# Turning softmax reciprocals without TensorE: GpSimd block copies and a VectorE block transpose, heads in two bank halves

## What was changed

TensorE no longer turns the reciprocals and ScalarE no longer copies them. VectorE forms them as one value per row and head (`rec_one`, 8 columns). Two units after the product GpSimd moves them in 16 copies of 32 partitions by 2 columns, each waiting for the one before, into `rec_moved`. In the next burst, eight units later, VectorE makes `rec_rep` by a block transpose of a broadcast view and normalises the product of the burst before; GpSimd splits those heads two units after that. The heads alternate between the two halves of bank 6, so a product waits for the normalisation of the second product before it. For the last four products the delays are shorter, and for the very last one VectorE makes the 16 copies itself. The pieces of a burst are no longer divided around the transposes, and two pieces of the last output projection start two units later.

```diff
--- before.py
+++ after.py
@@ -94,7 +94,7 @@
             pieces += pieces_of((b + 1) * VH, V, run(at + 116, 4) + run(at + 121, 3, 3, 3))
             pieces += pieces_of((b + 1) * G + 1, KQZ, run(at + 130, 4, 4, 4, 5, 1))
         else:
-            pieces += pieces_of(b, OUT, run(at + 110, 3, 3) + run(at + 118, 3, 3) + run(at + 124, 2, 2) +
+            pieces += pieces_of(b, OUT, run(at + 110, 3, 3) + run(at + 118, 3, 3) + run(at + 126, 2) + run(at + 129, 1) +
                                 run(at + 131, 1, 1))
         if b:
             pieces += pieces_of(b - 1, OUT, [range(at + 69 + 4 * t, at + 72 + 4 * t) for t in range(NT)])
@@ -122,6 +122,7 @@
 HALF_BLOCKS = ROWS4 // 2 * HPG
 RSTD_AT = 61
 DIRECT = PRODUCTS_ALL - NP // 2
+PROMPT, LAST = PRODUCTS_ALL - NP // G, PRODUCTS_ALL - 1
 END_LOADS = UNITS - UPG + 10
 X_END = [UNITS - U + at for at in (10, 10, 106, 106, 117, 117, 125, 125)]
 
@@ -171,6 +172,22 @@
 
     n = (u - slot) // PAIR - 1
     return [n] if (u - slot) % PAIR == 0 and 0 <= n < PRODUCTS_ALL else []
+
+
+def moved_at(u):
+    return [n for n in product_at(2, u) if n < LAST]
+
+
+def normalised_at(u):
+
+    return ([n for n in product_at(PAIR, u) if n < PROMPT] + [n for n in product_at(4, u) if PROMPT <= n < LAST] +
+            [n for n in product_at(0, u) if n == LAST])
+
+
+def heads_split_at(u):
+
+    return ([n for n in product_at(PAIR + 2, u) if n < PROMPT] + [n for n in product_at(5, u) if PROMPT <= n < LAST] +
+            [n for n in product_at(1, u) if n == LAST])
 
 
 def unit(u):
@@ -229,6 +246,8 @@
         half_sum = sb("half_sum", [P, PAIR])
         nonzero = sb("nonzero", [P, PAIR])
         rec_sum = sb("rec_sum", [P, PAIR])
+        rec_one = sb("rec_one", [P, PAIR])
+        rec_moved = sb("rec_moved", [P, PAIR])
         rec_rep = sb("rec_rep", [P, PAIR, HD])
         row_sum = sb("row_sum", [P, 2, PAIR])
         row_stats = sb("row_stats", [P, 6 + 6 * NT])
@@ -240,7 +259,7 @@
         ps = ctx.enter_context(nc.psum_tensor("ps", [P, 8, HALF], F32))
         side_bank = ps[:, 7, :]
         x_end = [x_ln[:, 0, :], x_ln[:, 1, :], x_res[:, 0, :], x_res[:, 1, :]]
-        heads_out, rec_out = ps[:, 6, 0:2 * P], ps[:, 6, 2 * P:4 * P]
+        heads_out = [ps[:, 6, 0:2 * P], ps[:, 6, 2 * P:4 * P]]
 
 
         s_zero, s_ident = sem("ident_zeroed"), sem("ident_ready")
@@ -269,7 +288,7 @@
         s_turn = sem("probs_turned")
         s_copy = [sem("first_half_copied"), sem("second_half_copied")]
         s_rec, s_rstep = sem("rec_ready"), sem("rec_step")
-        s_rt, s_rc = sem("rec_turned"), sem("rec_copied")
+        s_moved, s_rt = sem("rec_moved_to_heads"), sem("rec_turned")
         s_pv1, s_pv = sem("first_chunks_read"), sem("heads_ready")
         s_norm, s_ohi, s_olo = sem("o_norm_ready"), sem("o_hi_ready"), sem("o_lo_ready")
         s_ost = sem("o_stored")
@@ -325,6 +344,12 @@
 
         def bank_of(n):
             return ps[:, 4 + n % 4, :] if n < len(BEFORE) else side_bank
+
+        def rec_moves():
+
+            one = rec_one[:].rearrange("p (t h) -> p t h", h=HPG)
+            moved = rec_moved[:].rearrange("p (t j) -> p t j", j=ROWS4)
+            return [(moved[h * HD:(h + 1) * HD, :, j], one[j * HD:(j + 1) * HD, :, h]) for h in range(HPG) for j in range(ROWS4)]
 
         block = ctx.enter_context(nc.Block())
 
@@ -545,7 +570,7 @@
                         store_y(n, x_of, i)
                     next_x(n, kind, x_of, i)
                     next_weights(n, kind, x_of, i)
-                for n in product_at(6, u):
+                for n in product_at(PAIR + 6, u):
                     if n < DIRECT:
                         store_heads(n)
                 for xb, t in stats_at(u + 3):
@@ -641,6 +666,22 @@
                 pool.wait_ge(s_hi, done + 1)
                 pool.tensor_tensor(lo, whole, hi.bitcast(F32), ALU.subtract).then_inc(s_lo, 1)
 
+            def move_rec(n):
+
+                moves = rec_moves()
+                pool.wait_ge(s_rec, n + 1)
+                if n:
+                    pool.wait_ge(s_rt, n)
+                    pool.wait_ge(s_olo, n)
+                else:
+                    pool.wait_ge(s_leaf, 3)
+                    pool.wait_ge(s_lo, splits_before(NUMBER["k", 1, 1]))
+                for k, (to, one) in enumerate(moves):
+                    if k:
+                        pool.wait_ge(s_moved, len(moves) * n + k)
+                    pool.tensor_copy(to, one).then_inc(s_moved, 1)
+                pool.wait_ge(s_moved, len(moves) * (n + 1))
+
             def tile_norm(xb, t):
 
                 tile = x_ln[:, t % 2, :] if xb else x0[:, t, :]
@@ -682,8 +723,10 @@
                 b, ub = divmod(u, U)
                 for n, kind, g, i in finished_at(u - 1):
                     split(n, kind, g, i)
-                for n in product_at(2, u):
+                for n in heads_split_at(u):
                     heads_split(n)
+                for n in moved_at(u):
+                    move_rec(n)
                 for w in units_of([u + ADJ_AHEAD]):
                     if w % U < UPG and w % HPG == 0:
                         sum_adj(w // U, w % U // HPG)
@@ -731,27 +774,20 @@
             def times_v(n):
 
                 g = n // 4
-                if n:
-                    pe.wait_ge(s_norm, n)
+                if n >= 2:
+                    pe.wait_ge(s_norm, n - 1)
                 pe.wait_ge(s_copy[0], PAIR * (n + 1))
                 pe.wait_ge(s_copy[1], PAIR * (n + 1))
                 if n % (NP // VH) == 0:
                     pe.wait_ge(s_evac, NUMBER["v", n // (NP // VH), NT // TPV - 1] + 1)
                 for c in range(MC):
                     for h in range(HPG):
-                        mm = pe.matmul(ps[h * HD:(h + 1) * HD, 6, 0:2 * P],
+                        mm = pe.matmul(heads_out[n % 2][h * HD:(h + 1) * HD, :],
                                        v_sb[:, g // 2 % VH, c, (g % 2) * P + h * HD:(g % 2) * P + (h + 1) * HD],
                                        probT[:, h, c, :], start=(c == 0), stop=(c == MC - 1))
                     if c == MC // 2 - 1:
                         mm.then_inc(s_pv1, 1)
                 mm.then_inc(s_pv, 1)
-
-            def turn_rec(n):
-                pe.wait_ge(s_rec, n + 1)
-                for j in range(2):
-                    mm = pe.transpose(rec_out[:, j * P:(j + 1) * P],
-                                      rec_rep[:, j * HPG:(j + 1) * HPG].rearrange("p h d -> p (h d)"), ident[:])
-                mm.then_inc(s_rt, 1)
 
             def piece(n, part, parts, kind, g, i):
 
@@ -862,13 +898,7 @@
                 for n in product_at(0, u):
                     times_v(n)
                 for n, part, parts, kind, g, i in parts_at(u):
-                    if kind == "z":
-                        piece(n, part, parts, kind, g, i)
-                for n in product_at(0, u):
-                    turn_rec(n)
-                for n, part, parts, kind, g, i in parts_at(u):
-                    if kind != "z":
-                        piece(n, part, parts, kind, g, i)
+                    piece(n, part, parts, kind, g, i)
 
 
         @block.scalar
@@ -909,12 +939,6 @@
                 else:
                     act.activation(whole, bank_of(n), ACT.Relu).then_inc(s_evac, 1)
 
-            def copy_rec(n):
-                act.wait_ge(s_rt, n + 1)
-                if n:
-                    act.wait_ge(s_olo, n)
-                act.copy(o_norm[:], rec_out).then_inc(s_rc, 1)
-
             def first_hi(j, kind, i):
 
                 act.wait_ge(s_ft, j + 1)
@@ -947,8 +971,6 @@
                         probs(w)
                 for w in units_of([u]):
                     copy_turned(w)
-                for n in product_at(0, u):
-                    copy_rec(n)
 
 
         @block.vector
@@ -992,8 +1014,22 @@
                 dve.scalar_tensor_tensor(nonzero[:], half_sum[:], 0.0, nonzero[:], ALU.not_equal, ALU.max
                                          ).then_inc(s_rstep, 1)
                 dve.wait_ge(s_rstep, n * 4 + 4)
-                dve.tensor_tensor(rec_rep[:], nonzero[:].unsqueeze(2).to_broadcast([P, PAIR, HD]),
-                                  rec_sum[:].unsqueeze(2).to_broadcast([P, PAIR, HD]), ALU.mult).then_inc(s_rec, 1)
+                dve.tensor_tensor(rec_one[:], nonzero[:], rec_sum[:], ALU.mult).then_inc(s_rec, 1)
+
+            def move_last_rec():
+
+                moves = rec_moves()
+                dve.wait_ge(s_rec, LAST + 1)
+                dve.wait_ge(s_rt, LAST)
+                for to, one in moves:
+                    dve.tensor_copy(to, one).then_inc(s_moved, 1)
+
+            def turn_rec(n):
+
+                dve.wait_ge(s_moved, len(rec_moves()) * (n + 1))
+                if n:
+                    dve.wait_ge(s_norm, n)
+                dve.transpose(rec_rep[:], rec_moved[:].unsqueeze(2).to_broadcast([P, PAIR, HD])).then_inc(s_rt, 1)
 
             def tile_stats(xb, t):
 
@@ -1035,8 +1071,11 @@
```

(13 more changed lines are left out.)

## The program it belongs to

```python
h = jnp.maximum(_layernorm(x, axis=-1), 0.0)          # x: (8, 1024, 512)
q = split_heads(h @ Wq.T)                              # 16 heads of 32
k = split_heads(h @ Wk.T)
v = split_heads(h @ Wv.T)
bias = (adj + adj)[:, None]
a = jnp.einsum('bhnd,bhmd->bhnm', q, k) * scale + bias
row_nonzero = jnp.any(a != 0, axis=-1, keepdims=True)
a = jnp.where(row_nonzero, a, -jnp.inf)
p = jax.nn.softmax(a, axis=-1)
p = jnp.where(jnp.isnan(p), 0.0, p)
o = jnp.einsum('bhnm,bhmd->bhnd', p, v)
o = o.transpose(0, 2, 1, 3).reshape(B, N, D)
y = x + o @ Wo.T
```

## The kernel as it stood

| what | value |
|---|---|
| time, median of 3 runs | 2718.32 us (2715.86 to 2718.49) |
| the profiled execution's own time | 2716.93 us |
| its span in the profile | 2714.8 us |
| TensorE matmul busy | 2678.1 us (99%) |
| VectorE busy | 2196.5 us (81%) |
| ScalarE busy | 1991.5 us (73%) |
| GpSimd busy | 734.0 us (27%) |
| TensorE on the chain that ended last | 95% |
| granted TensorE clock | 0.999 |

### Profiler output for the unedited kernel

How to read it: one execution, slowest core, us unless ns; L and a number is a source line. 1 busy time by engine, 2 the same in 40 slices (tenths; PEclk the granted TensorE clock), 3 DMA queues, 4 the chain that set the end, 5 groups by cost and what they waited for, 6 DMA issues and landing times.

```text
span 2714.8 us, 60459 instructions
## 1 busy us (share of the span) xinstructions
PE 2678.1 (99%) x23360; PEld 2160.1 (80%) x23360; DVE 2196.5 (81%) x4149; ACT 1991.5 (73%) x3545; POOL 734.0 (27%) x1062
## 2 busy tenths in 40 slices
PE   7999999999999999999999999999999999999998
PEld 6787788888878888888888788887887888878776
DVE  6888878878888888888788877887878888788886
ACT  5777777777777777777777777777777777777774
POOL 3413224222332223322232232323224132141100
PEclk9999999999999999999999999999999999999999
DMA  6966467695676865768657685677766677666662
GB/s 211 294 176 194 139 185 210 174 263 158 179 220 172 243 174 176 210 191 242 177 167 206 203 238 156 186 197 216 210 179 185 189 223 205 176 183 173 183 190 78
DMA packets 269980, 524.56 MB, mean 193 GB/s; under 512 B 21377, under 2 KB 109441, under 8 KB 267649
## 3 DMA queue, kind: packets, MB, share of 16 engines
q1 hardware_dynamic: 269696, 520.70, 67.6%
HBM read 399.51 MB, written 121.11 MB: 192 GB/s over the span
## 4 chain that ended last, share of the span: by engine, by line
PE 95%; DMA 1%; DVE 1%; ACT 1%; issue 1%; SPq 0%; POOL 0%; POOLq 0%; DVEq 0%
PE ps L727 32%; PE ps L717 17%; PE ps L742 17%; PE ps L780 13%; PE ps L791 7%; PE ps L816 7%; PE ps L752 2%; PE ps L804 1%; PE ps L799 1%; PE ps L840 1%; DMA q_stack<-q_split 0%; DMA o_in<-o_split 0%; DVE probT L973 0%; DVE prob L963 0%; ACT prob L880 0%
## 5 line engine op out<-in xcount | busy, mean ns | idle before, releaser
L963 DVE CUSTOM_DVE_ANT_0 prob<-ps,adj_sb 128x1024 f32<-128x1024 f32 x1024 | 1252.1, 1223 | 267.2 <-PE ps L717 256.4
L880 ACT ACTIVATE prob<-prob,neg_max 128x1024 f32<-128x1024 f32 x1024 | 1180.6, 1153 | 133.5 <-DVE neg_max L963 132.2
L727 PEld LDWEIGHTS ps<-ident,prob 128*128 128x128 f32 x8192 | 942.9, 140 | 173.8 <-issue 41.2
L727 PE MATMUL ps<-ident,prob 128*128 128x128 f32 x8192 | 1069.6, 273 | 9.7 <-ACT probT L889 4.5
L973 DVE COPY probT<-ps 128x512 f32<-128x512 f32 x1024 | 703.9, 687 | 197.5 <-PE ps L742 132.7
L889 ACT COPY probT<-ps 128x512 f32<-128x512 f32 x1024 | 598.1, 584 | 234.0 <-PE ps L727 132.6
L717 PE MATMUL ps<-k_stack,q_stack 128*128 128x512 f32 x2048 | 658.4, 402 | 2.8 <-DMA q_stack<-q_split 2.0
L742 PE MATMUL ps<-probT,v_sb 128*32 128x256 f32 x8192 | 468.6, 381 | 0.0
L780 PE MATMUL ps<-hT_hi,w_proj 128*128 128x512 f32 x1024 | 437.5, 433 | 0.0
L742 PEld LDWEIGHTS ps<-probT,v_sb 128*32 128x32 f32 x8192 | 253.1, 110 | 200.3 <-issue 46.4
L717 PEld LDWEIGHTS ps<-k_stack,q_stack 128*128 128x128 f32 x2048 | 356.3, 189 | 59.6 <-DVE neg_max L963 2.9
(11 more groups left out here) (86 smaller groups left out, 1738.2 us busy)
## 6 DMA issues: line engine op xcount, KB each, us to landing
adj_sb<-in_adj SPq DMA_DIRECT2D x256, 512.0 KB, 4.2
q_stack<-q_split SPq DMA_DIRECT2D x252, 256.0 KB, 6.2
k_stack<-k_split SPq DMA_DIRECT2D x124, 512.0 KB, 8.3
k_split<-kf SPq DMA_DIRECT2D x63, 512.0 KB, 5.4
q_split<-qf SPq DMA_DIRECT2D x63, 512.0 KB, 6.4
w_proj<-w_split SPq DMA_DIRECT2D x62, 512.0 KB, 5.6
o_split<-o_hl SPq DMA_DIRECT2D x120, 256.0 KB, 6.7
x_ln<-in_x SPq DMA_DIRECT2D x116, 256.0 KB, 6.1
```

The source lines that it names most:

```text
L727: mm = pe.transpose(ps[:, 4 + half, c * P:(c + 1) * P], prob[:, u % DEEP, (4 * half + c) * P:(4 * half + c + 1) * P], ident[:])
L880: act.activation(prob[:, u % DEEP, :], prob[:, u % DEEP, :], ACT.Exp, bias=neg_max[:, n % 2, u % PAIR:u % PAIR + 1], scale=-1.0, accum_out ...
L963: dve.tensor_tensor_reduce(prob[:, u % DEEP, :], ps[:, 2 * (u % 2):2 * (u % 2) + 2, :].rearrange("p h m -> p (h m)"), adj_sb[:, tile % 2, ...
```

## A guess before measuring

TensorE was taken to bound the kernel where the change acts; 47 + 1 - 3 - 28 = 17 us saved gives 2701 us, leaned to 2698 for somewhat cheaper copies, range 2676 to 2724 us.

## Measured

The edit cost 0.71% of the run time.

| | before | after |
|---|---|---|
| time, median | 2717.09 us (4 runs) | 2736.63 us (4 runs, 2733.8 to 2738.57) |
| ratio | | 1.0071, 95% interval 1.0053 to 1.0088 |
| span | 2714.8 us | 2736.0 us |

The changed kernel is 19.5 us slower, 0.7%, and the interval leaves out no change. The forecast was 2698 us, faster.

A forecast was written before the change was run, and what follows sets the result against it.

The forecast's parts named there:

- the saving on TensorE: After each product TensorE no longer turns the reciprocals, 0.37 us on the path: 128 times, 47 us saved.
- the price on GpSimd: Sixteen chained copies, 4.3 us, ahead of the layernorm scaling make TensorE wait: 28 us charged.
- the slower case that it described itself: If each chained GpSimd copy takes 0.37 us, stalls grow and seven more appear: some 43 us more, about 2744 us.
- The estimate of a copy: On GpSimd, a one-column operation takes 194 ns, dependent ones stand 0.08 us apart; sixteen take 4.3 us.
- The stall of 1.25 us: TensorE waits about 1.25 us for GpSimd's layernorm scaling, three times in each of seven batches: 26 us.
- VectorE's extra work: An 8-column product and block transpose replace one 0.45 us operation, guessed 0.15 us more per product; only 3 us charged.
- the end path: The end of the kernel loses the turn and ScalarE's copy, about 1 us saved.
- the fourth place: The fourth layernorm tile place, with no layernorm split before it, costs little: 1 or 2 us.

## Looking back

### Why the prediction was wrong

The prediction had the saving on TensorE and the price on GpSimd in the right places and the wrong size on both sides: 47 us saved on TensorE less 28 us of waits, where the runs show about 21 us saved and about 40 us lost. Of the 36 us between its sum (a gain of 17) and the measurement (a loss of 19.5), 26 lie in the saving and 10 to 12 in the waits. Its range ended at 2724 us, below the 2744 us of the slower case that it described itself.

**The main cause of the slowdown is the 16 chained GpSimd copies ahead of urgent work in GpSimd's list; the prediction named it and priced it too low.** Added alone to the kernel before, they made it 38 us slower (2754.31 us against 2716.44), though GpSimd is busy only 40% of the time in the changed kernel. With the copies moved two units later and nothing else changed, the changed kernel took 2697.03 us instead of 2736.63: 40 us came back. The estimate of a copy was good: 183 ns measured where 194 were assumed, 3.84 us for all 16 where 4.3 were expected. The Trainium skill, GPSIMD Engine Reference, section 3.1 (Elementwise), puts VectorE's dispatch of one instruction at about 156 ns and says that GpSimd has two software hops where VectorE has one. The trace fits that: the same copy of two elements per partition took 160 ns on VectorE, at the end of the kernel, and 183 ns on GpSimd; that the second hop makes the difference is not shown.

TensorE waited for the scaling of a layernorm tile 21 times, as often as forecast, and in 18 of them for 1.13 us, where 1.25 had been worked out. What was missed are two places:

- *The first batch.* The stall of 1.25 us was worked out in a batch where pieces of the output projection stand between the product and the layernorm tile. The first batch has none of these, so TensorE arrives earlier: the scaling used to end 1.0 us before its tile was wanted there, and 3 us before in the later batches, and the copies put it off by some 4 us. The wait was 2.98 us each time. The three stretches of eight units lost 3.0 to 4.2 us each, against 1.0 us in the others, as in two of them the granted clock fell as well, which is told below. With the scaling ahead of the copies, and the copies left where they are, the kernel took 2703.59 us, 33 us less than the changed kernel; nearly all of it belongs to the layernorm tiles (the waits for them sum to 29.3 us), where 28 had been charged.
- *The q stack.* Not in the sum at all. The copies also stand ahead of the adjacency sums and of a split of q. The DMA queue waits for the sums before it issues the next adjacency load (166.9 us against 45.7), and what it issues behind that load, the rows of the q stack among it, goes out later. TensorE then waits up to 2.1 us at the start of a new group of heads, 8.4 us in seven times, where it waited once, for 2.0 us, before. With only the layernorm scaling moved forward this wait stayed (5.8 us in seven times); with the copies two units later it went, and 6.6 us with it (2703.59 to 2697.03). Whether the late adjacency load or the late split of q does more of it was not separated.

**The larger part of the miss: the saving on TensorE was taken at face value.** The sum took the 0.37 us that the chain gives the turned reciprocals, times 128, as 47 us. Without the transposes, and with everything else as before, the kernel was only 21 us faster, at most 0.17 us per product. Eight transposes take 0.87 us elsewhere, so two are worth 0.22 us. The other 0.15 us belongs to being first behind the product: a weight load that starts only when the product's matmuls end. Take the turn away and the next matmuls pay it (four transposes 0.59 us instead of 0.44). In the last batch a few turns saved nothing at all, as TensorE waited there for VectorE's copy of the probabilities anyway: 0.07 us with the turn, 0.30 us without it. Elsewhere the saving varies from 0.1 to 0.2 us per product, and no run parts the reasons. The Trainium skill, TensorEngine Tiling (Array Packing), section Key Properties, says that changing the tiling mode drains TensorE; the product is the 128x32 form and what mostly follows it the 128x128 form. The weight loader's pause of 0.41 us at that switch, behind 105 of the 128 products of the kernel before, fits that; behind the other 23 come first the small pieces of `z`, of the 128x32 form too, and the pause at the switch after them is 0.20 us. No run here shows the drain by itself.

**What held.** VectorE's extra work was nearly free, as charged: its wait for the product is still 127.0 us, and the changed kernel with its copies two units later comes within 2 us of the kernel that merely lost its transposes (2697.03 against 2695.26). In their traces 1.7 us of it lie in the last 24 units, where the reciprocals are turned early and TensorE waits up to 0.5 us for VectorE's copy right behind the block transpose. The prediction had counted 1 us gained on the end path; the changed kernel took 1.4 us longer than the old one for these 24 units and as long as the old one behind them. No run changed the end alone. At the layernorm tile four units after the first product of the group (the fourth place, charged with 1 or 2 us) nothing was lost: its scaling had 4.6 us to spare, more than the copies take. The way to the slower side that the prediction named, a copy of 0.37 us, is not what happened: the copies were a little cheaper than expected.

**The arithmetic in one line:** -21 us (transposes) + 33 (waits at the layernorm tiles) + 7 (q stack) = +19 us; measured +19.5. The 33 and the 7 are steps between versions of the changed kernel, so this sum alone proves little; the check from the other side is the copies added to the kernel before, 38 us where the two terms make 40.

### What to carry to other kernels

An engine that is idle most of the time still has a list in order: 4 us put in front of something that used to be ready only 1 to 3 us before another engine wanted it cost 38 us of a 2716 us kernel, and the same 4 us two units later cost nothing that could be seen. Follow every entry of that list behind the new work to its deadline, in the stretch where its reader arrives earliest (here the first batch), and also where the reader is only a DMA queue. And before a row's time is counted as saved, compare it with the same instructions elsewhere: what it has over their rate is likely the price of its place, and stays.

### What the runs showed of the hardware

In the changed kernel's first batch TensorE stood still for 2.98 us before a layernorm tile, three times in a row; after the second and third of these its matmuls ran slower. The stretches around the end of the third wait (the stretch and its length in us, then the busy us and instructions of PE, PEld, DVE, ACT and POOL, the granted clock as a share of 2.4 GHz, the DMA share and GB/s):

```profile
290.00:294.00 4.00, 1.44 (x10) 0.84 (x8) 2.59 (x6) 1.97 (x4) 3.04 (x16) 1.00 0.26 67
294.00:296.00 2.00, 1.47 (x6) 1.41 (x7) 0.00 (x0) 0.35 (x1) 0.39 (x1) 0.63 0.82 237
296.00:298.00 2.00, 2.00 (x11) 1.80 (x10) 1.23 (x2) 2.00 (x5) 1.60 (x2) 0.52 0.96 251
298.00:300.00 2.00, 2.00 (x15) 1.58 (x15) 1.85 (x4) 1.64 (x3) 1.05 (x2) 1.00 0.15 47
```

The clock fell to the lower level, 1.2 GHz, as TensorE resumed at 294.53, and by these shares it was low for 3.4 us in all. A burst of eight transposes took 1.85 us in it where about 1.1 is usual, so the same wait cost more: the eight units around the second and the third wait took 3.83 and 4.23 us longer than before the change, those around the first, where the clock did not fall, 3.02 us.

It is not the order of the waits that decides. With the copies alone added to the kernel before, TensorE stood still for 2.85, 2.84 and 2.85 us at the same three places, and there the clock fell at the first and the second and stayed up at the third (the same columns; TensorE resumed at 254.08 and at 298.81):

```profile
254.00:258.00 4.00, 3.92 (x16) 3.56 (x17) 1.47 (x3) 2.80 (x5) 2.05 (x3) 0.50 0.94 275
298.00:300.00 2.00, 1.19 (x9) 1.09 (x10) 0.07 (x1) 0.53 (x2) 0.66 (x1) 1.00 0.94 314
```

None of the 18 waits of 1.1 us in the later batches of the changed kernel was followed by a lower clock, and in the versions without the long waits it stayed up there too. What makes it fall at one such wait and not at another was not tried.
